# Two homes for lent rows, more rows lent, and half passes whose work on TensorE is reordered

## The chip, the core and the metric

The kernel runs on one core of one Trainium2 chip. The metric is the device time of one execution in microseconds (us). The engines are TensorE (PE in the profile; PEld is its weight load), VectorE (DVE), ScalarE (ACT), GpSimd (POOL) and SyncE (SP), each with its own stream of instructions. They meet only at semaphores: a wait stops everything behind it on the same engine.

## The reference

The input is 2048 samples with 26 fields of 8 indices each into a table of 125000 rows of 64 floats (256 bytes).

```
pooled = emb_table[x].sum(axis=2)            # 2048 x 26 x 64
feat = pooled.reshape(x.shape[0], -1)        # 2048 x 1664
for w1, b1, w2, b2 in three blocks:          # hidden widths 1024, 1024, 512
    h = relu(feat @ w1 + b1)
    feat = relu(h @ w2 + b2 + feat)
return sigmoid(feat @ lin_w + lin_b)
```

## The kernel before, in words

Everything is float32. The batch is cut into passes: seven WIDE ones of 256 samples (2 units of 128), one NARROW of 128, and two half passes (HALF) of 64 samples. The 1664 features are 13 chunks of 128 columns, a chunk being two fields.

**Gathering.** A fill is one field of one unit: 8 members (indices), each fetched for 128 samples by one indirect DMA of GpSimd (`column`, line 300). 52 fills make a WIDE pass. Fills of chunks 0 to 11 land in 12 slots of the tile `rows`; GpSimd refills a slot when VectorE has pooled what it held. Chunk 12 lands in the tile `shared`, which has a home for each unit and field. Of each of its fields four members are "lent": SP (field 0) and ACT (field 1) fetch their rows one by one, 32 row copies to a load, four loads to a member (lines 801 and 683). The indices of a pass are in `idx_a` (chunks 0 to 6) and `idx_b` (7 to 12), loaded by SP. In a half pass a partition has half of the members of a sample, so one fill of 8 gathers makes a chunk, and the matmul that turns it also adds the halves.

**Pooling.** VectorE sums the 8 members (line 363, in half passes line 358) and increments `fills_pooled`. TensorE turns the pooled chunk (`turn`), VectorE copies it to `feat` (line 376), and TensorE adds the chunk's product to the first layer's sums (`first_matrix`). Between the chunks of the later layers VectorE pools the first 19 fills of the next pass.

**Matrices.** The six weight matrices are cut into 12 pieces and stream through four slots, each piece in 4 DMAs by SP (line 760), which go out in between SP's row copies: a piece is loaded when the one in its slot has been used. In a WIDE or NARROW pass the weights are TensorE's stationary operand. In a half pass they are the moving one: the sums of a layer are made in two parts, copied (line 439, ACT 711), turned back by TensorE (line 596) and finished by VectorE and, in the last pass, ACT (lines 428 and 722). A layer with 13 chunks has one that fits in no pair, the odd one: its products had the weights stationary (line 585).

**Order of ACT's program.** `fetch(p)` waits until the homes of pass p-1 are pooled and issues the rows of pass p; then `finish(p-1)` waits for VectorE's copy of the logits, computes the sigmoid and stores. VectorE's `copy_logits(p)` waits for `prob_ready`, that is for ACT's sigmoid of pass p-1.

## Time and profile before

| | us |
|---|---|
| median of 3 runs | 4086.54 (4085.58 to 4087.01) |
| the profiled execution | 4085.37 |
| its span, first to last instruction | 4083.5 |
| GpSimd busy in it | 3023.9 (74%) |
| TensorE busy | 2169.5 (53%) |
| VectorE busy | 833.5 (20%) |

GpSimd's gathers show as busy for 0.94 us each; the time between two of them is called issue and isn't counted as busy. The granted TensorE clock is 0.783 of full speed in the mean. It is given as a share of full speed: 0.50 is 1.2 GHz and 1.00 is 2.4 GHz.

### The profile page before, as it was taken

The page shows a single profiled execution, that of the slowest core. Times are in us where ns is not written, and L with a number is a line of the kernel's source. Part 1 is how long each engine was busy: PE and PEld are TensorE (multiplying, and loading weights), DVE is VectorE, ACT ScalarE, POOL GpSimd, SP SyncE. Part 2 cuts the span into 40 slices and gives each one's busy share as a digit, 9 for nine tenths or more (in the row PEclk, how much of TensorE's full clock was granted, in tenths as well). Part 3 has the DMA queues.
Part 4 walks back from the last instruction along what each step waited for, and adds up shares of the span by engine and source line. Part 5 has one row for each costly group of instructions (what it writes and reads, how often), then busy time and mean ns, then how long its engine had stood idle before and what let it go on. Part 6 is the DMA issues. An engine that isn't in the chain of part 4 may idle for free.

```text
span 4083.5 us, 60206 instructions
## 1 busy us (share of the span) xinstructions
PE 2169.5 (53%) x9960; PEld 1751.2 (43%) x9960; DVE 833.5 (20%) x1468; ACT 23.9 (1%) x56; POOL 3023.9 (74%) x3210
## 2 busy tenths in 40 slices
PE   0031296513965139651496415954168531797987
PEld 0020185412854138530484304843157421685844
DVE  0011121211212122121221212212122111223331
ACT  0000000000000000000000000000000000000001
POOL 7777777777777777777777777777777777777771
PEclk9965598756987569775798757977589765898998
DMA  2332153431534325342253522444234442446895
GB/s 66 71 67 45 29 146 96 128 79 37 147 92 130 72 45 150 88 136 60 63 136 87 146 46 76 131 93 140 38 92 123 105 128 29 138 124 219 301 379 191
DMA packets 281807, 456.21 MB, mean 112 GB/s; under 512 B 95574, under 2 KB 128998, under 8 KB 281382
## 3 DMA queue, kind: packets, MB, share of 16 engines
q1 hardware_dynamic: 162112, 344.52, 27.4%
q0 software_dynamic: 102528, 105.19, 11.8%
q10 hardware_dynamic: 16742, 2.26, 1.9%
q14 instruction: 332, 2.72, 0.2%
q8 instruction: 93, 1.52, 0.2%
HBM read 451.66 MB, written 0.01 MB: 111 GB/s over the span
## 4 chain that ended last, share of the span: by engine, by line
POOL 53%; issue 20%; SPq 12%; PE 11%; DMA 3%; DVE 1%; POOLq 0%; DVEq 0%; ACT 0%
POOL rows L300 50%; SPq L801 9%; PE sums L632 6%; POOL shared L300 3%; SPq L277 2%; PE sums L543 2%; DMA weights<-in_w 1%; PE first_sum L530 1%; DMA rows<-in_emb_table,idx_b 1%; SPq L760 1%; DMA shared<-in_emb_table,idx_b 1%; PE first_sum L543 0%; DVE pooled L363 0%; PE sums L567 0%; PE first_sum L585 0%
## 5 line engine op out<-in xcount | busy, mean ns | idle before, releaser
L300 POOL DMA_INDIRECT rows<-in_emb_table,idx_a x1792 | 1691.0, 944 | 551.7 <-issue 546.8
L300 POOL DMA_INDIRECT rows<-in_emb_table,idx_b x1280 | 1207.7, 943 | 390.7 <-issue 387.6
L632 PE MATMUL sums<-hidden,weights 128*128 128x256 f32 (+1 forms) x4160 | 911.8, 380 | 177.7 <-DMA weights<-in_w 177.0
L632 PEld LDWEIGHTS sums<-hidden,weights 128*128 128x128 f32 x4160 | 772.4, 197 | 318.0 <-issue 214.4
L506 PE MATMUL turned<-ident,pooled 128*128 128x128 f32 x195 | 53.0, 367 | 1253.5 <-DVE pooled L363 1223.3
L363 DVE TENSOR_REDUCE pooled<-rows 128x64 f32<-128x512 f32 x360 | 363.3, 1017 | 1412.0 <-DMA rows<-in_emb_table,idx_b 1151.5
L530 PE MATMUL first_sum<-feat,weights 128*128 128x256 f32 (+1 forms) x1664 | 469.8, 450 | 297.2 <-DVE feat L376 220.3
L632 PE MATMUL sums<-feat,weights 128*128 128x256 f32 (+1 forms) x2496 | 539.6, 381 | 131.4 <-DMA weights<-in_w 131.4
L506 PEld LDWEIGHTS turned<-ident,pooled 128*128 128x128 f32 x195 | 28.9, 177 | 1276.8 <-DVE pooled L363 1239.3
L632 PEld LDWEIGHTS sums<-feat,weights 128*128 128x128 f32 x2496 | 470.4, 199 | 199.2 <-issue 136.1
L530 PEld LDWEIGHTS first_sum<-feat,weights 128*128 128x128 f32 x1664 | 377.4, 243 | 370.9 <-issue 119.6
L399 DVE SCALAR_TENSOR_TENSOR sums<-sums,vecs,feat 128x256 f32<-128x256 f32 (+1 forms) x312 | 148.5, 476 | 759.7 <-PE sums L632 750.8
L408 DVE TENSOR_SCALAR hidden<-sums,vecs 128x256 f32<-128x256 f32 (+1 forms) x96 | 44.8, 467 | 565.6 <-PE sums L632 560.5
L300 POOL DMA_INDIRECT shared<-in_emb_table,idx_b x132 | 124.5, 944 | 40.2 <-issue 39.6
L403 DVE TENSOR_SCALAR feat<-sums 128x256 f32<-128x256 f32 (+1 forms) x312 | 127.2, 408 | 10.7
L376 DVE COPY feat<-turned 128x256 f32<-128x256 f32 (+2 forms) x130 | 47.2, 365 | 222.7 <-PE turned L506 211.0
L645 PE MATMUL first_sum<-feat,vecs 128*1 128x256 f32 (+1 forms) x208 | 58.7, 370 | 0.9 <-DVE feat L403 0.2
L363 DVE TENSOR_REDUCE pooled<-shared 128x64 f32<-128x512 f32 x30 | 30.5, 1015 | 118.3 <-DMA shared<-in_emb_table,idx_b 105.6
L543 PE MATMUL sums<-weights,hidden 128*64 128x384 f32 x320 | 54.5, 491 | 0.0
L543 PE MATMUL first_sum<-weights,feat 128*64 128x512 f32 x104 | 35.8, 778 | 5.7 <-DVE feat L376 5.7
L543 PE MATMUL sums<-weights,feat 128*64 128x256 f32 (+1 forms) x416 | 34.7, 327 | 0.0
L439 DVE COPY hidden<-sums 64x384 f32<-64x384 f32 (+2 forms) x30 | 14.2, 473 | 92.4 <-PE sums L543 92.0
(48 smaller groups left out, 266.3 us busy)
## 6 DMA issues: line engine op xcount, KB each, us to landing
shared<-in_emb_table ACTq DMA_DIRECT2D x8192, 0.2 KB
shared<-in_emb_table SPq DMA_DIRECT2D x7680, 0.2 KB
weights<-in_w SPq DMA_DIRECT2D x140, 768.0 KB
weights<-in_w SPq DMA_DIRECT2D x70, 1024.0 KB
weights<-in_w SPq DMA_DIRECT2D x80, 896.0 KB
weights<-in_w SPq DMA_DIRECT2D x100, 384.0 KB
rows<-in_emb_table,idx_a POOLq DMA_INDIRECT x1792
weights<-in_w SPq DMA_DIRECT2D x50, 512.0 KB
```

Source lines behind the costliest of these rows:

```text
L277: _, vals = nc.values_load_multi_w_load_instructions(lent_at[f][n:n + 1, bass.ds(p * LOADED, LOADED)], engines=[engine], min_val=0, max_va ...
L300: return pool.indirect_dma_start(out=to[:, at * DIM:(at + 1) * DIM], out_offset=None, in_=table, in_offset=bass.IndirectOffsetOnAxis(ap=id ...
L363: nc.vector.tensor_reduce(out=pooled[:, g, u, f * DIM:(f + 1) * DIM], in_=source.rearrange("p (b d) -> p d b", b=BAG), axis=AX_X, op=ALU.a ...
L376: nc.vector.tensor_copy(feat[:, k - 1, 0:N], turned[:, (k - 1) % 2, 0:N]).then_inc(feat_copied, 1)
L399: nc.vector.scalar_tensor_tensor(out=total, in0=total, scalar=vecs[:, col:col + 1], in1=feat[:, m, 0:N], op0=ALU.add, op1=ALU.add).then_in ...
L403: nc.vector.tensor_scalar_max(feat[:, m, 0:N], total, 0.0).then_inc(feat_ready, 1)
L506: last = nc.tensor.transpose(turned[:, k % 2, u * P:(u + 1) * P], pooled[:, k, u, :], ident[:, :])
L530: last = nc.tensor.matmul(first_sum[:, m, 0:N], block_of(j, k, m), feat[:, k, 0:N], start=(k == 0 and m % PER_BANK == 0), stop=(k == CHUNK ...
L543: return nc.tensor.matmul(part_sum(i, x)[g * HALF_N:(g + 1) * HALF_N, 0:part.blocks * P], inputs[:, k, 0:HALF_N], weights[:, part.piece % ...
L632: last = nc.tensor.matmul(sums[:, bank, 0:N], block_of(j, k, m), inputs[:, k, 0:N], start=(k == 0), stop=(k == ROWS[i] - 1))
L645: last = nc.tensor.matmul(first_sum[0:1, 0, 0:N], vecs[:, col:col + 1], feat[:, k, 0:N], start=(k == 0), stop=(k == CHUNKS - 1))
L801: sp.dma_start(lent_home(u, 0, b, j * LOADED + s), row_of(at[s])).then_inc(sp_landed[u][j], 16)
```

## The change

- **Two homes.** In a WIDE pass unit 0 lends in chunk 7 with home 0, unit 1 in chunk 12 with home 1. So a home is free for the next pass in the middle or at the end of a pass, and ACT and SP begin the rows of the next pass then. NARROW uses home 0, the first half pass home 1, the last one home 0.
- **More is lent.** ACT has 5 members of unit 1's field instead of 4 (36 loads a WIDE pass for 32). The first half pass lends 2 and 3 members (was 0 and 2), the last 0 and 3 (was 0 and 2).
- **SP** puts its weight parts between shares 0.4 and 0.92 of its loads (was 0 to 0.75), and loads `idx_b` for the pass itself ahead of unit 1's rows. In its NARROW stage it issues the first half pass's rows too.
- **ACT's end** is fetch NARROW, fetch first half, finish last WIDE, fetch last half, finish NARROW, finish first half.
- **Half passes.** VectorE copies a chunk directly after it has pooled it. TensorE holds the products of chunks 7 to 11 until chunk 11 is turned, then does them and 12 residual additions, and then chunk 12. Each layer's two parts are turned back amid the products of the other part or of the next layer. The odd block's products have the weights moving, half of the inner chunks in each half of the partitions, and the turn back adds the two halves (`odd_products`).

```diff
-WIDE = Kind(2, 8, (4, 4))
-NARROW = Kind(1, 8, (4, 4))
-HALF = Kind(1, 4, (0, 2))
+WIDE = Kind(2, 8, ((0, 7), (1, 12)), ((4, 4), (4, 5)))
+NARROW = Kind(1, 8, ((0, 12),), ((4, 4),))
+HALVES = [Kind(1, 4, ((1, 12),), ((2, 3),)), Kind(1, 4, ((0, 12),), ((0, 3),))]
...
+            def odd_products(i, inputs, ks):
+                part = HALF_PARTS[i][0]
+                half = len(ks) // GROUPS
+                for n, j in product(range(half), range(GROUPS)):
+                    k = ks[j * half + n]
+                    last = nc.tensor.matmul(
+                        part_sum(i, 0)[j * HALF_N:(j + 1) * HALF_N, part.blocks * P:(part.blocks + 1) * P],
+                        inputs[:, k, 0:HALF_N], block_of(part.piece, k, part.odd),
+                        start=False, stop=(n == half - 1), skip_group_check=True)
...
+                for k in range(LASTK):
+                    turn(p, KINDS[p], k)
+                    if k < HELD:
+                        first_products(k)
+                for k in range(HELD, LASTK):
+                    first_products(k)
+                for x in range(2):
+                    residual(1, x, range(LASTK))
+                turn(p, KINDS[p], LASTK)
+                first_products(LASTK)
+                residual(1, 1, (LASTK,))
+                turn_back(p, 0, 0)
...
             def fetch(p, kind):
-                act.wait_ge(fills_pooled, BASE + fills_before(p))
-                act.sem_inc(act_fetch_begun, 1)
                 for n, (u, b, j) in enumerate(loads_of(kind, 1)):
+                    home, _ = kind.homes[u]
+                    if (b, j) == (0, 0):
+                        act.wait_ge(fills_pooled, home_freed(p, home, 1))
+                        act.sem_inc(act_fetch_begun, 1)
...
-            for p in range(WIDE_PASSES, PASSES):
-                fetch(p, KINDS[p])
-                finish(p - 1, KINDS[p - 1])
+            fetch(PASSES - 3, NARROW)
+            fetch(PASSES - 2, KINDS[-2])
+            finish(PASSES - 4, WIDE)
+            fetch(PASSES - 1, KINDS[-1])
+            finish(PASSES - 3, NARROW)
+            finish(PASSES - 2, KINDS[-2])
...
-                stage(p, WIDE, p + 1, p - 1, 0.75)
+                stage(p, WIDE, [(p, WIDE)], p - 1, 0.4, 0.92)
```

GpSimd, from the end of the WIDE passes' loop to the end of the program, first before and then after (the rows `shared` are homes; xN is the number of gathers):

```order
108 L300 DMA shared<-in_emb_table,idx_b 128x64 x16
...
111 L300 DMA rows<-in_emb_table,idx_a 128x64 x112
112 L300 DMA rows<-in_emb_table,idx_b 128x64 x80
113 L300 DMA shared<-in_emb_table,idx_b 128x64 x8
114 L300 DMA rows<-in_emb_table,idx_a 128x64 x56
115 L300 DMA rows<-in_emb_table,idx_b 128x64 x40
116 L300 DMA shared<-in_emb_table,idx_b 128x64 x6
117 L300 DMA rows<-in_emb_table,idx_a 128x64 x56
118 L300 DMA rows<-in_emb_table,idx_b 128x64 x40
119 L300 DMA shared<-in_emb_table,idx_b 128x64 x6
```

```order
68 L332 DMA shared<-in_emb_table,idx_b 128x64 x4
...
70 L332 DMA shared<-in_emb_table,idx_b 128x64 x4
...
112 L332 DMA shared<-in_emb_table,idx_b 128x64 x4
...
114 L332 DMA shared<-in_emb_table,idx_b 128x64 x3
...
119 L332 DMA shared<-in_emb_table,idx_b 128x64 x8
...
122 L332 DMA shared<-in_emb_table,idx_b 128x64 x3
...
125 L332 DMA shared<-in_emb_table,idx_b 128x64 x5
```

The 16 gathers into homes at the end of a WIDE pass are now 8 in chunk 7 and 7 in chunk 12; the half passes have 3 and 5 where they had 6 and 6.

ACT at the end of its rows, first before and then after (a TENSOR_LOAD and 32 row copies are one load; ACTIVATE prob is a finish):

```order
234 L694 ACTIVATE prob<-logits,head_bias 1x128 [waits logits_copied]
235 L698 DMA out<-prob 1x128 [waits prob_ready]
236 L277 TENSOR_LOAD lent_at [waits prob_stored,fills_pooled]
237 L683 DMA shared<-in_emb_table 1x256 x32
...
251 L683 DMA shared<-in_emb_table 1x256 x32
252 L694 ACTIVATE prob<-logits,head_bias 1x64 [waits logits_copied]
```

```order
261 L776 ACTIVATE prob<-logits,head_bias 1x256 [waits logits_copied]
262 L780 DMA out<-prob 1x256 [waits prob_ready]
263 L309 TENSOR_LOAD lent_at [waits prob_stored,fills_pooled]
264 L765 DMA shared<-in_emb_table 1x256 x32
...
286 L765 DMA shared<-in_emb_table 1x256 x32
287 L776 ACTIVATE prob<-logits,head_bias 1x128 [waits logits_copied]
288 L780 DMA out<-prob 1x128 [waits prob_ready]
289 L776 ACTIVATE prob<-logits,head_bias 1x64 [waits logits_copied,prob_stored]
```

Before, the NARROW pass's finish (1x128) stood ahead of the last pass's rows; now it stands behind them, and there are 12 loads for 8.

TensorE in the last pass from the last turns to the second layer, first before and then after:

```order
315 L502 MATMUL turned<-halves,pooled 128x64
316 L543 MATMUL first_sum<-weights,feat 64x512 x4
317 L502 MATMUL turned<-halves,pooled 128x64
318 L543 MATMUL first_sum<-weights,feat 64x512 x2
319 L596 MATMUL turned<-ident,hidden 128x128 x2
320 L596 MATMUL first_sum<-ident,hidden 128x128 x2
321 L567 MATMUL sums<-ident,feat 64x128 x12
322 L572 MATMUL first_sum<-feat,ident 128x64
323 L543 MATMUL sums<-weights,hidden 64x384 x16
324 L585 MATMUL first_sum<-hidden,weights 128x64 x8
```

```order
323 L536 MATMUL turned<-halves,pooled 128x64 x5
324 L572 MATMUL first_sum<-weights,feat 64x256 x20
325 L595 MATMUL sums<-ident,feat 64x128 x12
326 L536 MATMUL turned<-halves,pooled 128x64
327 L572 MATMUL first_sum<-weights,feat 64x256 x4
328 L595 MATMUL sums<-ident,feat 64x128
329 L619 MATMUL turned<-ident,hidden 128x128 x2
330 L572 MATMUL sums<-weights,hidden 64x384 x4
331 L619 MATMUL first_sum<-ident,hidden 128x128 x2
332 L572 MATMUL sums<-weights,hidden 64x384 x12
333 L584 MATMUL sums<-weights,hidden 64x128 x8
```

The residual additions (L567, now L595) went ahead of chunk 12's turn, the products of five chunks stand between the turns of chunks 11 and 12, and the second half's turn back stands inside the next layer's products. In the profile each of these float32 matmuls shows as two instructions.

## Rows read from the trace of the kernel before

**Rows 1.** The page's part 5: GpSimd's gathers | busy, mean of one | idle before.

```profile
L300 POOL DMA_INDIRECT rows<-in_emb_table,idx_a x1792 | 1691.0, 944 | 551.7 <-issue 546.8
L300 POOL DMA_INDIRECT rows<-in_emb_table,idx_b x1280 | 1207.7, 943 | 390.7 <-issue 387.6
...
L300 POOL DMA_INDIRECT shared<-in_emb_table,idx_b x132 | 124.5, 944 | 40.2 <-issue 39.6
```

**Rows 2.** Timeline of GpSimd: start us, us, instruction, idle before it.

```profile
3.97 1.10 POOL L300 DMA_INDIRECT rows<-in_emb_table,idx_a  x1 [2.50 <-issue]
5.37 0.94 POOL L300 DMA_INDIRECT rows<-in_emb_table,idx_a  x1 [0.30 <-issue]
...
3876.51 0.94 POOL L300 DMA_INDIRECT shared<-in_emb_table,idx_b  x1 [0.30 <-issue]
3880.27 0.94 POOL L300 DMA_INDIRECT rows<-in_emb_table,idx_a  x1 [2.82 <-DVE pooled L358]
...
4006.35 0.94 POOL L300 DMA_INDIRECT shared<-in_emb_table,idx_b  x1 [0.30 <-issue]
```

**Rows 3.** Timeline of ACT: its row copies (L683) by pass, and a finish.

```profile
421.18 10.31 ACTq L683 DMA_DIRECT2D shared<-in_emb_table  x32
...
508.19 433.45 ACTq L683 DMA_DIRECT2D shared<-in_emb_table  x1024
...
2506.28 430.11 ACTq L683 DMA_DIRECT2D shared<-in_emb_table  x1024
2936.42 1.28 ACT L694 ACT_TABLE_LOAD   x1 [495.00 <-issue]
...
3505.15 210.54 ACTq L683 DMA_DIRECT2D shared<-in_emb_table  x512
...
3759.79 101.35 ACTq L683 DMA_DIRECT2D shared<-in_emb_table  x256
...
3883.76 99.32 ACTq L683 DMA_DIRECT2D shared<-in_emb_table  x256
```

**Rows 4.** SP's timeline, with the last weight part for TensorE's wait at 785.8.

```profile
379.96 55.86 SPq L801 DMA_DIRECT2D shared<-in_emb_table  x142
...
766.04 19.79 DMA weights<-in_w
...
2874.78 86.59 SPq L801 DMA_DIRECT2D shared<-in_emb_table  x224
...
3873.06 0.34 SPq L746 DMA_DIRECT2D idx_a<-in_half_idx  x1
```

**Rows 5.** Timeline of VectorE at the start of the last pass.

```profile
3953.93 0.21 DVE L384 COPY logits<-first_sum 1x64 f32<-1x64 f32 x1 [0.43 <-PE first_sum L607]
...
3962.33 1.03 DVE L358 TENSOR_REDUCE pooled<-rows 128x128 f32<-128x512 f32 x1
```

**Rows 6.** Timeline of the last chunk: VectorE and TensorE.

```profile
4008.92 1.02 DVE L358 TENSOR_REDUCE pooled<-shared 128x128 f32<-128x512 f32 x1 [6.40 <-issue]
...
4013.04 1.98 PE L543 MATMUL first_sum<-weights,feat 128*64 128x512 f32 x4 [0.32 <-DVE feat L376]
...
4016.86 3.31 PE L567 MATMUL sums<-ident,feat 128*64 128x128 f32 x24
...
4020.72 5.58 PE L543 MATMUL sums<-weights,hidden 128*64 128x384 f32 x32
```

**Rows 7.** TensorE busy (x instructions), granted clock, DMA share, GB/s, in two stretches.

```profile
4020.00:4021.00 1.00, 1.00 (x5) 0.50 0.98 334
4021.00:4022.00 1.00, 1.00 (x8) 0.92 1.03 393
```

**Rows 8.** Timeline of the tail's layers and the final activation.

```profile
4026.23 2.00 PE L585 MATMUL first_sum<-hidden,weights 128*128 128x64 f32 x16
...
4033.47 0.44 PE L596 MATMUL turned<-ident,hidden 128*128 128x128 f32 x2
...
4034.94 11.45 PE L543 MATMUL sums<-weights,feat 128*64 128x256 f32 x104
...
4081.70 0.30 ACT L694 ACTIVATE prob<-first_sum,head_bias 1x64 f32<-1x64 f32 x1 [1.02 <-PE first_sum L607]
```

More of the change, by code:

```diff
@@ L169, in chunks_made, with landed_by @@
-    def chunks_made(i):
-        odd = HALF_LAYERS[i][1]
-        return ([] if odd is None else [(odd, None, None)]) + [
-            (chunk_of(part, t, j), j, n) for _, part, t, n in turns(i) for j in range(GROUPS)]
+        return before(p, lambda kind: len(in_slots(kind)) // SLOTS * BAG * 16)
+    def landed_by(p, of, home, f):
+        return before(p + 1, lambda kind: sum(of(kind, u, f) for u in range(kind.units)
+                                              if kind.homes[u][0] == home))
@@ new lines, in slot_freed @@
+    def slot_freed(p, kind, m):
+        if m >= SLOTS:
+            return fills_before(p) + (BASE + in_slots(kind)[m - SLOTS] + 1)
+        kind_before = KINDS[p - 1] if isinstance(p, int) and p else WIDE
+        return fills_before(p) + (BASE - len(fills(kind_before)) + in_slots(kind_before)[m - SLOTS] + 1)
+    HALF_N = samples_of(HALVES[0])
+    HALF_MEMBERS = HALVES[0].members
+    GROUPS = P // HALF_N
+    Part = namedtuple("Part", "piece first blocks odd end")
+    Turn = namedtuple("Turn", "i x t n chunks made")
@@ L818, in kind_after @@
[L818 to L819 removed]
+                            share = (2 * step + s // (LOADED // 2) + 1) / steps
+                            loaded = load_due(max(loaded, min(parts, int((share - first) / (last - first) * parts))))
+                    if kind is NARROW and (q, n) == (p, len(loads_of(of, 0)) - 1):
+                        load_second_half()
+                if not loads:
+                    load_second_half()
```

501 lines of the change are left out of this document (270 added, 231 removed).

## The prediction, made before the changed kernel was timed

> **What bounds the kernel now.** I read the page first: its groups of GpSimd (POOL) instructions, then GpSimd's timeline from end to end. The gathers of line 300 are 3204 (1792 + 1280 + 132), with 3023.2 us busy and 982.6 us idle in front of them, nearly all of it "issue" [rows 1]. That is 4005.8 / 3204 = 1.25 us for each, and the timeline shows them back to back from 3.97 to 4007.3 us [rows 2]. The one real gap is 2.5 us at 3880. So the time is: 4.0 us of start, 3204 gathers at 1.25 us, and a tail of 76.2 us from the end of the last gather to the end of the span (4083.5). TensorE, VectorE and the DMA engines are covered in the first part and count only in the tail. Against its own span the run took 1.9 us more (4085.4), and the median of the runs is another 1.2 above that (4086.5), so I add 3.0 to a span.
>
> **Fewer gathers.** A wide pass issued 48 x 8 + 4 x 4 = 400 gathers and now 399 (17 lent members for 16); seven of them save 7. The first half pass drops from 102 to 99, the last from 102 to 101. The sum is 11 x 1.25 = **13.7 us**, on the path as long as nothing else makes GpSimd wait.
>
> **The Trainium skill against this term.** The profile shows a wide pass with the 16 DMA engines busy 0.38 of the time on average, and 1.0 in parts of the half passes, yet the gathers keep their 1.25 us there too [rows 2]. The Trainium skill (page "Trainium Kernel Development and Optimization", Key Constraints) says that DMAs from SP, ACT and POOL share the same 16 engines, so that issuing from several saves only the sequencer's issue time. By it the term would be 0 if bytes were the limit; the rows say that issue is the limit, so I keep 13.7.
>
> **Who carries the lent rows.** ScalarE's queue (ACT) had 32 loads of 32 rows in a wide pass and now has 36. In the six later wide passes its row copies took from 430.1 to 433.5 us, with the value load of 2.3 us ahead of the first [rows 3]: on average 434.1 / 32 = 13.57 us a load. In the first pass the last of the 32 loads ended at 431.5 from a start of 6.1: 13.29 us. The plain code of the last three passes gives 13.30, 12.96 and 12.70 (210.5, 101.4 and 99.3 us for 16, 8 and 8, with the 2.3 us each). Finishing a pass (table load, activation, store) costs about 4.7 us, an estimate from the 1.28 us load and the gap to the next step. So ACT needs 36 x 13.57 + 4.7 = 493.2 us a pass where GpSimd needs 399 x 1.25 = 498.9. It holds, by 5.7 us, and it used to idle some 60. SP has 32 loads and 48 weight parts: 457 us before [rows 4], within 499. The deadlines are safe: two homes that are used at chunks 7 and 12 allow a fetch to start up to 290 us into the pass before.
>
> **A wait that this brings.** The new order of ACT's program is: rows of the narrow pass, of the first half pass, finish of the last wide pass, rows of the last half pass, and only then the finish of the narrow pass. VectorE may copy the first half pass's logits only after that finish (copy_logits waits for prob_ready), and all pooling of the last pass stands behind this copy. ACT's chain: 6.1 + 36 x 13.29 = 484.5; six passes of 493.2 give 3443.7; 16 loads at 13.30: 3656.5; 12 at 12.96: 3812.0; finish 3.4; 12 at 12.70: 3967.8; activation: **3968.5**. Before, this copy ran at 3953.9 without a wait [rows 5]. The first half pass's matrices, done at 3953.6 before, will be done some 10 us earlier, near 3943 (gathers and lent rows earlier, shorter layers), so VectorE and TensorE stand about 25 us.
>
> **Catching up.** Twelve chunks are then due. Now VectorE pools a chunk, waits for its turn and copies it before the next: 1.02 pooling, 0.13, 0.36 turn, 0.1, 0.23 copy, about 1.9 us a chunk (before 1.37, the pitch at 3962 [rows 5]). While TensorE is at its lower clock the first two cost about 3.05 (0.62 turn and 1.98 of products between). Seven chunks with products: 6.1 + 9.3 = 15.4; five turns alone, at the low clock again, about 2.15 each: 10.8. With 0.4 for the copy of logits: 26.6, so the held work starts at 3995.1. GpSimd ends at 4007.3 - 13.7, perhaps 2 later for the first item under "smaller places", and chunk 11 alone would have allowed a start near 3990. ACT's lateness thus costs about 5 us of the tail's gain.
>
> **The tail.** Before: last pooling at 4008.9, then chunk 11's products (left until then), turn, products of chunk 12 at 4013.0, residual additions of 3.31 us, and the second layer's products at 4020.7 [rows 6]. In the last pass products 7 to 11 and 12 residual additions are now held until chunk 11 has been turned: at the low clock 5 x 1.98 + 3.31 = 13.2 us, half of it at the high one. The granted clock stood at 0.50 until 4021 although TensorE was busy from 4010.1, and rose to 0.92 and 1.00 then [rows 7]. I take 4.5 us at the low clock and 4.4 at the high: 9 us, to 4004.1. Ends of this item: 6.6 (high throughout) and 13.2. Then 0.8 for turn and copy, and 1.85 for half of the products (0.54), copy (0.53), turn back (0.3), first activation (0.3) and the waits between: layer 1 starts at **4006.8**, where before it was 4020.7.
>
> From there to the final activation it was 4081.7 - 4020.7 = 61.0 us [rows 6, 8]. Changes: the odd chunk's 16 products took 2.00 us and are now 16 of 128 columns, at half of 11.45 / 104 each, 0.9 us; twice, and 0.6 for the small layer: -2.8. Turning back between layers stood open for some 4.4 us (4033.5 to 4034.9 is the longest) [rows 8]; now 26 turns go amid products, at about 0.18 each 4.7, and I allow 0.9 for waits behind them. The final copies and activations overlap with seven head products: -0.6. Residuals -0.6. Sum 61.0 - 2.6 = 58.4. End: 4006.8 + 58.4 + 1.8 (activation to the span's end) = **4067.0**, 16.5 us below 4083.5, and 4070 for the median. Without ACT's wait it would be 4065.
>
> **Smaller places.** (1) In the second wide pass SP starts its stage at 435.8 instead of 504, but weights only begin after 0.4 of its loads. The first weight piece for the next pass is then issued whole near 797 and lands 20 us later, as it did before [rows 4], at 816. GpSimd refills a slot only when the fill 12 slots earlier is pooled. TensorE's first product, 5 us, lets VectorE go on to fill 19, whose slot GpSimd wants at 502.9 + 319.6 = 822.5. I get 824: a stall of 2 us, with bounds 0 and 10; later passes are 40 us earlier each. (2) The 2.5 us gap at 3880 came from the last pass's index load, issued at 3873.1 [rows 4]. The narrow pass's own end moves by 13.7 us, since its lent rows are no longer late, and this load by about 9; I keep 1 to 2 us of gap. (3) No product of the tail waited for a weight DMA before; the layers start 14 us earlier, but their pieces are asked for by the same uses, so I put nothing there.
>
> **Rivals.** *ACT's finish decides even more.* At 13.62 us a load (the largest of the six passes) the finish comes at 3982, 13.5 us later, and every microsecond goes to the end: 4083. Four extra loads beside SP's constant issue speak for it; fewer weights per load against it. *Slower.* 216 loads in the wide passes multiply any price: 0.1 us a load is 21.6 us. At 13.9 us ACT needs 505 a pass, more than GpSimd, and the time is 4070 + 0.33 x 216 = 4141. It decides from 13.69 us a load (4070 + 25); against it, no pass showed over 13.62. *No wait.* If the loads in company cost 13.3 as in the first pass, the finish comes at 3910, VectorE is ready at 3943, and the time is 4065, or 4060 without the two stalls and with the high clock in the held work. *Held work does nothing.* If the clock stays low through it and falls after, 4.2 us more there and some 5 in layer 1: 4079. *The stall in pass 1 is 10 us*: it moves GpSimd's end to 4001, and the time to 4074.
>
> **How the numbers follow.** My forecast and its neighbourhood (4066 to 4077, the stall in pass 1 among it) 0.50; no wait (4058 to 4066) 0.21; ACT's late finish at 4078 to 4094: 0.13; clock low: 0.07; slower: 0.09. The range 4059 to 4085 leaves out 0.09 above, a few per cent of the late finish, and 0.05 below. A measurement of this kernel tells 0.2% (8.2 us) from no change: faster means below 4078.4, slower above 4094.7. Faster 0.76, same 0.15, slower 0.09.
>
> **What would show it.** Gathers 3193 at 1.25 us, with no wait over a few microseconds: the last ends near 3994. ACT's activation for the narrow pass directly after its last row copies, at 3968, and VectorE's copy of logits waiting about 25 us for it. Held products start near 3995 and layer 1 near 4007, 58 us before the final activation. If ACT's activation stands at 3950 or earlier, my longest term is wrong and the time is near 4062; if GpSimd waits in many passes, the sum falls.

## The result: half a per cent slower, and where it shows

| | before | after |
|---|---|---|
| median of 5 runs, us | 4086.54 (4084.75 to 4087.01) | 4107.74 (4099.27 to 4113.21) |
| the profiled execution / its span | 4085.37 / 4083.5 | 4108.49 / 4106.6 |
| end of the last gather | 4007.3 | 4026.3 |
| from there to the end of the span | 76.2 | 80.3 |

The ratio is 1.0051 (95% interval 1.0040 to 1.0063). The forecast was 4070 with a range up to 4085, so sign and range both missed. The span is 39.6 us longer than the 4067.0 of the forecast: 30.7 of them ahead of the end of the last gather (forecast 3995.6) and 8.9 behind it (80.3 for 71.4).

**GpSimd.** Its two largest kinds of wait in the kernel after, and every gather of its timeline with more than 0.7 us of idle time ahead of it, with the last gather behind them:

```profile
POOL rows L332 <- issue: 933.3, 3050, 2.5
POOL rows L332 <- DVE pooled L396: 39.1, 20, 23.8
```

```profile
3.97 1.10 POOL L332 DMA_INDIRECT rows<-in_emb_table,idx_a  x1 [2.50 <-issue]
...
685.78 0.94 POOL L332 DMA_INDIRECT rows<-in_emb_table,idx_a  x1 [23.78 <-DVE pooled L396]
...
697.00 0.94 POOL L332 DMA_INDIRECT rows<-in_emb_table,idx_a  x1 [1.55 <-DVE pooled L396]
...
827.52 0.94 POOL L332 DMA_INDIRECT rows<-in_emb_table,idx_b  x1 [0.93 <-DVE pooled L396]
...
839.74 0.94 POOL L332 DMA_INDIRECT rows<-in_emb_table,idx_b  x1 [2.53 <-DVE pooled L396]
...
855.18 0.94 POOL L332 DMA_INDIRECT rows<-in_emb_table,idx_b  x1 [5.75 <-DVE pooled L396]
...
3900.48 0.94 POOL L332 DMA_INDIRECT rows<-in_emb_table,idx_a  x1 [2.35 <-DVE pooled L391]
...
4025.39 0.94 POOL L332 DMA_INDIRECT shared<-in_emb_table,idx_b  x1 [0.30 <-issue]
```

The 3193 gathers went at 1.25 us, as those of [rows 2] did. Five of the gaps lie between 662 and 856 us; without the usual 0.30 each they make 33.0 us, 24.7 in the two before 700 us and 8.3 in the three behind 820. Before, there was none there. The saved 11 gathers (13.7 us) are in the sum, and the stall is 2.4 times as large.

**Who stops GpSimd there.** TensorE's waits from 500 to 1000 us in the kernel after, its row at the end of the longest, VectorE's row behind it, and SP's timeline ahead of it:

```profile
PE sums L713 <- DMA weights<-in_w: 109.7, 3, 97.2
```

```profile
675.16 25.18 PE L713 MATMUL sums<-feat,weights 128*128 128x256 f32 x104 [97.17 <-DMA weights<-in_w]
```

```profile
683.55 0.48 DVE L441 TENSOR_SCALAR hidden<-sums,vecs 128x256 f32<-128x256 f32 x1 [104.56 <-PE sums L713]
683.95 1.02 DVE L396 TENSOR_REDUCE pooled<-rows 128x64 f32<-128x512 f32 x1
```

```profile
435.46 0.40 SPq L839 DMA_DIRECT2D idx_a<-in_r_x  x1
438.35 183.54 SPq L896 DMA_DIRECT2D shared<-in_emb_table  x432
621.95 4.17 SPq L847 DMA_DIRECT2D weights<-in_w  x2
626.22 13.13 SPq L896 DMA_DIRECT2D shared<-in_emb_table  x16
639.40 0.40 SPq L847 DMA_DIRECT2D weights<-in_w  x1
642.12 12.51 SPq L896 DMA_DIRECT2D shared<-in_emb_table  x16
654.68 0.41 SPq L847 DMA_DIRECT2D weights<-in_w  x1
```

TensorE wanted its next piece at 675.16 - 97.17 = 578.0. SP was in the middle of 432 row copies and issued its first weight part at 621.95, since the parts now start at share 0.4 of its loads. Four parts make a piece, and the fourth was issued at 654.68, so it was whole only at 675. VectorE, which pools the next pass between the layers, stood for 104.6 us, no slot came free, and GpSimd ran out of slots. Before, the same stage of SP had its first weight part out at 514.30:

```profile
508.70 5.55 SPq L801 DMA_DIRECT2D shared<-in_emb_table  x16
514.30 0.40 SPq L760 DMA_DIRECT2D weights<-in_w  x1
514.79 5.13 SPq L801 DMA_DIRECT2D shared<-in_emb_table  x16
```

and TensorE's longest wait from 500 to 1000 us was 16.0 us (49.5 in five waits). The chain repeats weakly: 57.3 us of TensorE's waits for weights between 1000 and 1500, 31.9 and 9.9 in the next two windows of 500, with no stall of GpSimd.

**The end.** ACT's finish of the narrow pass, and VectorE's rows that answer to [rows 5]:

```profile
4006.20 0.40 ACT L776 ACTIVATE prob<-logits,head_bias 1x128 f32<-1x128 f32 x1 [157.82 <-issue]
```

```profile
4006.70 0.21 DVE L417 COPY logits<-first_sum 1x64 f32<-1x64 f32 x1 [28.09 <-ACT prob L776]
...
4008.61 0.23 DVE L459 COPY feat<-turned 128x64 f32<-128x64 f32 x1 [0.78 <-PE turned L536]
...
4011.52 0.23 DVE L459 COPY feat<-turned 128x64 f32<-128x64 f32 x1 [1.75 <-PE turned L536]
```

VectorE stood 28.1 us for ACT's finish, which came at 4006.2 and not at 3968.5. Then the 12 chunks follow at 2.91 us with products between and 1.93 without, with the granted clock at 0.50 all the way from 4006 to 4036. ACT leads the chain that ended last, from the page (of before it was POOL 53%):

```profile
ACTq 79%; issue 16%; DMA 3%; PE 2%; DVE 0%; ACT 0%; DVEq 0%
```

Where ACT's time went is seen in its timeline at the end of the first pass, and in the chain of waits there:

```profile
975.97 1.28 ACT L776 ACT_TABLE_LOAD   x1 [975.83 <-issue]
977.26 0.51 ACT L776 ACTIVATE prob<-logits,head_bias 1x256 f32<-1x256 f32 x1
977.93 0.26 ACTq L780 DMA_DIRECT2D out<-prob  x1
999.31 0.78 ACTq L765 DMA_DIRECT2D shared<-in_emb_table  x2
```

```profile
977.93 14.36 DMA out<-prob
```

From the table load to the next row copy it is 23.3 us, where the forecast had 4.7 and a value load of 2.3. The store takes 14.36 us (17.14 a pass later, and 19.0 to 20.9 in the four passes after that), and ACT waits for it directly behind it. From the last row copy of a pass to the next value load it was 21.1 to 27.6 us in the six finishes inside the loop. From here to the rows of the narrow pass (3491.77) ACT took 498.5 us for each of five passes in the mean (491.6 to 501.5), not 493.2. The row copies themselves were quicker than forecast: 471.4 + 2.3 us for 36 loads is 13.16 a load, not 13.57.

**The tail behind that** answers to [rows 6 to 8]. TensorE, and its busy time, granted clock, DMA share and GB/s in two stretches:

```profile
4036.62 7.35 PE L572 MATMUL first_sum<-weights,feat 128*64 128x256 f32 x40
4043.80 1.69 PE L595 MATMUL sums<-ident,feat 128*64 128x128 f32 x24
4045.42 0.43 PE L536 MATMUL turned<-halves,pooled 128*128 128x64 f32 x2
...
4048.21 1.51 PE L572 MATMUL sums<-weights,hidden 128*64 128x384 f32 x8 [0.36 <-DVE hidden L479]
...
4053.94 1.04 PE L584 MATMUL sums<-weights,hidden 128*64 128x128 f32 x16
```

```profile
4036.00:4042.00 6.00, 6.00 (x28) 3.62 (x30) 1.27 (x2) 0.00 (x0) 0.00 (x0) 0.50 0.54 204
4042.00:4044.00 2.00, 2.00 (x21) 1.28 (x20) 0.00 (x0) 0.00 (x0) 0.00 (x0) 0.91 0.00 0
```

The held work took 7.35 + 1.69 = 9.0 us, the clock rose from 0.50 (1.2 GHz) to the upper level inside it, layer 1 started 2.7 us later, and the final activation stood at 4104.84, 56.6 us after layer 1 (61.0 before).

### The profile page after: what moved, and what is told of

It reads as the page before. It is cut to its first block, busy times and chain, and to the rows that moved or that the text cites. A ratio compares the mean times of both kernels' runs of the same rounds, so it can differ in the third digit from the quotient of the medians.

```text
span 4106.6 us, 63458 instructions
## 1 busy us (share of the span) xinstructions
PE 2118.1 (52%) x10076; PEld 1723.6 (42%) x10076; DVE 836.8 (20%) x1471; ACT 24.4 (1%) x57; POOL 3013.6 (73%) x3199
## 4 chain that ended last, share of the span: by engine, by line
ACTq 79%; issue 16%; DMA 3%; PE 2%; DVE 0%; ACT 0%; DVEq 0%
ACTq L765 62%; ACTq L309 16%; DMA out<-prob 3%; PE sums L572 1%; PE first_sum L572 1%; PE turned L536 0%; DVE pooled L391 0%; PE sums L595 0%; ACT prob L776 0%; PE turned L619 0%; ACTq L752 0%; PE sums L584 0%; PE first_sum L619 0%; DVE feat L459 0%; ACTq L749 0%
## 5 line engine op out<-in xcount | busy, mean ns | idle before, releaser
L713 PE MATMUL sums<-hidden,weights 128*128 128x256 f32 (+1 forms) x4160 | 878.7, 371 | 32.6 <-DMA weights<-in_w 32.6
L713 PEld LDWEIGHTS sums<-hidden,weights 128*128 128x128 f32 x4160 | 751.2, 192 | 159.9 <-issue 67.0
L713 PE MATMUL sums<-feat,weights 128*128 128x256 f32 (+1 forms) x2496 | 522.7, 372 | 176.2 <-DMA weights<-in_w 176.2
L713 PEld LDWEIGHTS sums<-feat,weights 128*128 128x128 f32 x2496 | 458.1, 194 | 238.9 <-issue 179.3
L332 POOL DMA_INDIRECT shared<-in_emb_table,idx_b x121 | 114.2, 944 | 36.9 <-issue 36.9
L409 DVE COPY feat<-turned 128x256 f32<-128x256 f32 (+1 forms) x104 | 41.3, 401 | 146.6 <-PE turned L540 146.6
L572 PE MATMUL first_sum<-weights,feat 128*64 128x256 f32 x208 | 42.0, 562 | 5.1 <-DVE feat L459 5.1
L536 PE MATMUL turned<-halves,pooled 128*128 128x64 f32 x52 | 16.9, 425 | 40.2 <-DVE pooled L391 40.2
```

The lines of the kernel that those rows point to most:

```text
L332: return pool.indirect_dma_start(out=to[:, at * DIM:(at + 1) * DIM], out_offset=None, in_=table, in_offset=bass.IndirectOffsetOnAxis(ap=id ...
L572: last = nc.tensor.matmul(part_sum(i, x)[j * HALF_N:(j + 1) * HALF_N, 0:part.blocks * P], inputs[:, k, 0:HALF_N], weights[:, piece % WSLOT ...
L713: last = nc.tensor.matmul(sums[:, bank, 0:N], block_of(j, k, m), inputs[:, k, 0:N], start=(k == 0), stop=(k == ROWS[i] - 1))
```

## Experiments

All ratios are to the kernel before, measured beside it on the same chip. e1 to e4 ran on one chip, e5 to e8 on a second, e9 to e11 on a third and e12 on a fourth. "Tail" is from the end of the last gather to the end of the profiled span. On the chip of the first four runs the kernel before had a median of 4094.58 us (one execution at 4085.49, the other 24 at 4093.15 to 4095.59), on the others 4085.26 to 4086.39, so microseconds are compared inside a profile, and kernels by their ratios.

| run | ratio (95%) | span | last gather ends | tail |
|---|---|---|---|---|
| after | 1.0051 (1.0040 to 1.0063) | 4106.6 | 4026.3 | 80.3 |
| e1_logits | 1.0017 (1.0008 to 1.0027) | 4092.0 | 4025.5 | 66.5 |
| e2_weights | 1.0092 (1.0072 to 1.0112) | 4115.7 | 4013.1 | 102.6 |
| e3_both | 1.0012 (1.0001 to 1.0024) | 4085.4 | 4018.6 | 66.8 |
| e4_store | 1.0015 (1.0005 to 1.0024) | 4102.6 | 4035.8 | 66.8 |
| e5_all | 0.9997 (0.9988 to 1.0006) | 4083.2 | 4017.6 | 65.6 |
| e6_store_only | 1.0025 (1.0015 to 1.0035) | 4095.7 | 4029.1 | 66.6 |
| e7_halves_only | 0.9975 (0.9965 to 0.9984) | 4074.2 | 4008.5 | 65.7 |
| e8_no_hold | 0.9995 (0.9986 to 1.0005) | 4082.5 | 4018.5 | 64.0 |
| e9_narrow_weights | 0.9966 (0.9953 to 0.9979) | 4073.1 | 4006.3 | 66.8 |
| e10_nw_no_hold | 0.9961 (0.9948 to 0.9974) | 4066.6 | 4002.7 | 63.9 |
| e11_nw_old_store | 1.0035 (1.0023 to 1.0047) | 4080.3 | 4003.9 | 76.4 |
| e12_idx_own | 0.9940 (0.9926 to 0.9953) | 4061.4 | 3993.4 | 68.0 |

The profiled executions of e1, e2, e3 and e11 were at the low end of their runs (4093.86 for a median of 4101.63, 4117.54 for 4129.66, 4087.27 for 4101.83, 4082.16 for 4101.26): their rows tell mechanisms, their ratios the price.

### Is it ACT's finish, and is it the weights?

**e1_logits: VectorE need not wait for ACT's finish.**

```diff
+        logits_b = sb("logits_b", [1, HALF_N])
...
-                dve.wait_ge(prob_ready, p + 1)
+                if isinstance(p, int) and p == PASSES - 2:
+                    to = logits_b
+                else:
+                    dve.wait_ge(prob_ready, p + 1)
+                    to = logits
```

> One edit: the first half pass's logits go to a tile of their own, so VectorE's copy of them no longer waits for ACT's sigmoid of the narrow pass (28.1 us in the changed kernel). Theory A (two causes stand one behind the other at the end: ACT's late finish at 4006, and behind it GpSimd's last gather at 4026, late by 33 us from the second wide pass's weights): the copy moves to about 3979, GpSimd's end stays at 4026, held products start near 4023, end of span 4097, 9 us less. Rival B (ACT's finish alone is the cause of the loss): about 4066. Rival C (the tail is bound by something else): no change.

ACT's finish of the narrow pass came at 4003.0, as late as in the changed kernel, but VectorE copied at 3977.4 with nothing to wait for. The tail fell from 80.3 to 66.5 us, so the logits wait cost 13.8 us in the changed kernel, and the ratios differ by as much (1.0051 and 1.0017 are 13.9 us apart). Theory A had 9 us. The stall of GpSimd stayed (22.2 us the longest gap, behind a wait of TensorE for weights of 94.8 us).

**e2_weights: SP's weights from share 0.2.**

```diff
-                stage(p, WIDE, [(p, WIDE)], p - 1, 0.4, 0.92)
+                stage(p, WIDE, [(p, WIDE)], p - 1, 0.2, 0.8)
```

> One edit: in the wide passes SP places its weight parts between shares 0.2 and 0.8 of its loads, not 0.4 and 0.92. Theory A: TensorE's wait of 97 us for the first piece in the second wide pass goes, GpSimd's 33 us of stalls with it, its last gather ends at 3993 to 3995; but ACT's chain of row copies and stores is untouched, its finish of the narrow pass stays near 4006, and the span stays at 4103 to 4107. Rival D (the weights are the whole loss): 4070 or less, and ACT's finish comes earlier too, since it waited for homes.

The stall in the second wide pass is gone: TensorE's longest wait from 500 to 1000 us is 17.7 us. Two other waits took its place. GpSimd's only gap but the first, and VectorE's copy:

```profile
3763.59 0.94 POOL L332 DMA_INDIRECT rows<-in_emb_table,idx_a  x1 [21.97 <-DMA idx_a<-in_half_idx]
```

```profile
4016.72 0.21 DVE L417 COPY logits<-first_sum 1x64 f32<-1x64 f32 x1 [57.82 <-ACT prob L776]
```

GpSimd is 13 us earlier, ACT's finish (4016.2) 10 us later, so the wait for it doubled and costs 102.6 - 66.8 = 35.8 us of tail beside e3, the same kernel without that wait. Theory A was right in the stall and wrong in both its times: the last gather ended at 4013.1 for 3993 to 3995, the span at 4115.7 for 4103 to 4107. A stall that goes shows the one that it covered: this is the slowest kernel of all. The first row is a wait that neither theory had: SP loads the first half pass's indices behind all 24 loads and 48 weight parts of its narrow stage, and GpSimd wanted them at 3742.

**e3_both**, both edits together.

> Both edits: own tile for the first half pass's logits, weight parts between 0.2 and 0.8. Theory A: GpSimd ends at 3993 to 3995, nothing waits for ACT's finish, the span is about 4061 to 4064 and the time 4064 to 4067, below the kernel before by 0.5%. If a third cause is left (ACT's last rows landing late, at 4006, which the pooling of the last chunk needs), the span stays at 4088 to 4094: the last rows of ACT land at 4006 to 4008, 14 us behind GpSimd's end.

The tail is 66.8 us again and the second wide pass has no stall, but GpSimd stood 19.2 us at 3768.7 for the same indices. Ratio 1.0012: two of three causes removed, and still no gain. Theory A had left that wait out, so its span of 4061 to 4064 was missed by 21 us.

**e4_store: e2 and ACT's wait for its store moved**, so that it meets the wait only ahead of the next sigmoid.

```diff
+                act.wait_ge(prob_stored, p * 16 + 16)
                 nc.scalar.activation(prob[:, 0:N], total, ACT.Sigmoid,
...
-                act.wait_ge(prob_stored, p * 16 + 16)
```

> Weight parts between 0.2 and 0.8, and ACT waits for a pass's store of its probabilities only ahead of the next sigmoid, not directly behind the store. Theory A (in the changed kernel ACT's wide pass is 474 us of loads and some 24 us of finish, of which 14 to 17 us is the wait for the store): ACT gains some 18 us a pass, its finish of the narrow pass comes near 3890 to 3900, well before the first half pass's matrices are done, and the span is 4061 to 4064. Rival E (ACT is held by its 36 loads or by the homes, not by the store): the finish stays at 4000 or later and the span above 4095.

ACT's finish of the narrow pass moved from 4016.2 in e2 to 3929.8, 30 us later than theory A had it, and VectorE's copy did not wait for it (tail 66.8). The wait for the half pass's indices grew to 36.1 us (3785.9), and took it all: the span is 4102.6 for a forecast 4061 to 4064.

### All at once, and one part alone

**e5_all: the edits of e1, e2 and e4, and the half pass's indices after four of its loads.**

```diff
+                    if kind is NARROW and q > p and n == 3:
+                        load_next_idx()
...
-                if not (isinstance(p, int) and p == PASSES - 1):
-                    sp.wait_ge(fills_pooled, fills_before(p) + (BASE + IDX_HALF * len(fills(kind)) // CHUNKS))
-                    load_idx(p + 1, KINDS[p + 1] if isinstance(p, int) else WIDE, 0)
+                if kind is not NARROW and not (isinstance(p, int) and p == PASSES - 1):
+                    load_next_idx()
```

> Four repairs together on the changed kernel: weight parts between shares 0.2 and 0.8 of SP's loads, a logits tile of its own for the first half pass, ACT's wait for its store moved ahead of its next sigmoid, and the index load for the first half pass issued after four loads of that pass's rows instead of after all. Theory (three waits, each behind an issue order, and nothing else, took the gain): no wait of GpSimd over 3 us besides the index gap of about 2.4 us, the last of 3193 gathers ends at 3994 to 3998, the tail from there is 66.8 us as in the three runs that had no logits wait, span 4061 to 4066, ratio to the kernel before 0.994 to 0.996. Rival (every wait removed is replaced by another, since SP's and ACT's queues have no slack with 17 lent members): some wait of 10 us or more stands on GpSimd or in the tail, span 4075 or more, ratio 0.998 or more. If the cost of the store is what puts ACT late, its last-row waits are gone too: the rows for the narrow pass's finish end before 3935.

The rival's ratio and span came out: 0.9997 and 4083.2. Its reason, queues without slack for 17 lent members, did not: e12 below has the same members and runs at 0.9940. The whole timeline of GpSimd has one gap left besides the start, and TensorE one long wait ahead of it:

```profile
3891.82 0.94 POOL L333 DMA_INDIRECT rows<-in_emb_table,idx_a  x1 [26.64 <-DMA idx_a<-in_half_idx]
```

```profile
3600.82 4.35 PE L718 MATMUL sums<-feat,weights 128*128 128x256 f32 x11 [34.03 <-DMA weights<-in_w]
```

```profile
3871.84 0.28 DVE L422 COPY logits<-first_sum 1x128 f32<-1x128 f32 x1 [0.47 <-PE first_sum L731]
```

These are the last pass's indices. SP may load them when seven chunks of the first half pass are pooled, and VectorE pools these behind the narrow pass's layers, which ended at 3871.8. They were late because TensorE stood 34 us for a weight piece at 3566.8: the narrow stage of SP has its own shares, 0.6 to 0.98, and its first weight part went out at 3553.

**e6_store_only**: the changed kernel with the store's wait moved, and nothing else.

> The changed kernel with one edit: ACT waits for its store ahead of its next sigmoid, not directly behind the store. Theory: ACT gains 14 to 19 us a pass, its sigmoid of the narrow pass comes before 3950, VectorE's copy of the first half pass's logits waits for nothing; GpSimd's stall of some 33 us in the second wide pass stays, since weights are issued as before. So the span is like that of the run with a logits tile of its own, 4090 to 4094, ratio 1.000 to 1.002. Rival (ACT's queue is bound by its row copies and the store's wait only hides in that): the sigmoid stays later than 3980, the logits wait stays above 10 us and the ratio above 1.003. A second rival: ACT's earlier rows put more load on the DMA engines in the second wide pass, and the stall grows past 40 us.

ACT finished the narrow pass at 3932.3, 74 us earlier, and VectorE's wait for it went (tail 66.6). GpSimd's gaps between 660 and 860 us stayed and add up to 34 us. So ACT was late by the store's wait, not by its rows. The ratio, 1.0025, and the span, 4095.7, are just above what the theory gave.

**e7_halves_only: only the half passes' new order**, with homes, lent members (3204 gathers), SP and ACT as in the kernel before, but for a pass's second index load, which stands at the start of its own stage of SP.

```diff
-WIDE = Kind(2, 8, ((0, 7), (1, 12)), ((4, 4), (4, 5)))
+WIDE = Kind(2, 8, ((0, 12), (1, 12)), ((4, 4), (4, 4)))
-HALVES = [Kind(1, 4, ((1, 12),), ((2, 3),)), Kind(1, 4, ((0, 12),), ((0, 3),))]
+HALVES = [Kind(1, 4, ((0, 12),), ((0, 2),)), Kind(1, 4, ((0, 12),), ((0, 2),))]
...
-                stage(p, WIDE, [(p, WIDE)], p - 1, 0.4, 0.92)
+                stage(p, WIDE, [(p, WIDE)], p - 1, 0, 0.75)
-            stage(PASSES - 3, NARROW, [(PASSES - 3, NARROW), (PASSES - 2, KINDS[-2])], PASSES - 4, 0.6, 0.98)
+            stage(PASSES - 3, NARROW, [(PASSES - 3, NARROW)], PASSES - 4, 0, 1)
```

> The half passes' new order alone (held products, turns back amid other products, odd products with moving weights, copy directly after pooling), with the homes at chunk 12, the number of lent members, ACT's and SP's order as in the kernel before. 3204 gathers. Theory (this part gains about 9 to 10 us in the tail and costs nothing elsewhere): last gather ends at 4006 to 4008, the tail from there is 66.5 to 67.5 us where it was 76.2 before, span 4073 to 4076, ratio 0.997 to 0.998. Rival (the shorter tail seen so far came from the homes or from weights that were ready earlier): tail over 72 us, ratio above 0.999.

The theory holds, a little off in its parts: the last gather ends at 4008.5 (1.3 later than before, behind an index gap of 3.7, and 0.5 above the theory), the tail is 65.7 for 76.2 (66.5 to 67.5 in the theory), the ratio 0.9975. Of the tail's 10.5 us 6.2 lie ahead of layer 1 (7.2 us from the last gather's end to its start, 13.4 before), and 4.3 between layer 1 and the final activation (56.6 for 61.0), where turns back go amid products and the odd products have the weights moving. This half of the change is worth 10 us by itself. The other half, with its SP and ACT order, turned that into a loss of 21.

**e8_no_hold**: e5 without held products.

```diff
-    HELD = PIECES[1][1]
+    HELD = CHUNKS - 1
```

> As the run with all four repairs, but no products are held: each turn of chunks 7 to 11 in the half passes is followed by its product. Theory of the prediction (held work raises the clock before the first layer, and costs what is put off): held work took 9 us, of which five products; without it chunk 11's own product, the 12 residual additions (3.3 us) remain behind the last gather, but the clock rises later, as before at about layer 1. The two about balance: tail 64 to 70 us, within 3 us of the run with held products. Rival A (holding is what shortens the tail): tail 70 us or more. Rival B (holding costs): tail 63 or less, and the kernel without it is the faster one.

0.9995 for 0.9997, and the tail is 64.0 for 65.6: the two can't be told apart by the timed runs, and the profile puts holding 1.6 us behind. TensorE in the two around the last turns, first without holding, then with it:

```profile
4017.60 2.87 PE L600 MATMUL sums<-ident,feat 128*64 128x128 f32 x24
4021.31 0.43 PE L541 MATMUL turned<-halves,pooled 128*128 128x64 f32 x2 [0.84 <-DVE pooled L392]
```

```profile
4014.66 5.85 PE L577 MATMUL first_sum<-weights,feat 128*64 128x256 f32 x40
4020.34 1.69 PE L600 MATMUL sums<-ident,feat 128*64 128x128 f32 x24
4021.97 0.43 PE L541 MATMUL turned<-halves,pooled 128*128 128x64 f32 x2
```

Without holding TensorE waits 0.84 us for the last chunk's rows: it had done all else by then. With holding it is TensorE that is late. The clock rises in both, at 1.00 from 4018 with the held work and from 4020 without it. So the tail's gain does not come from holding. What both have and the kernel before had not, ahead of layer 1: the residual additions ahead of the last turn instead of behind it [rows 6], and copies that directly follow the pooling.

### Following the next wait

**e9_narrow_weights**: e5, and the narrow stage's weights earlier.

```diff
-            stage(PASSES - 3, NARROW, [(PASSES - 3, NARROW), (PASSES - 2, KINDS[-2])], PASSES - 4, 0.6, 0.98)
+            stage(PASSES - 3, NARROW, [(PASSES - 3, NARROW), (PASSES - 2, KINDS[-2])], PASSES - 4, 0.4, 0.98)
```

> The run with all four repairs, and SP's weight parts of the narrow stage between shares 0.4 and 0.98 of its loads instead of 0.6 and 0.98. In the run before, TensorE waited 34.0 us for a weight piece in the last wide pass, the narrow pass's layers ended at 3871.6, and GpSimd stood 26.6 us for the last pass's indices, which SP may only load when VectorE has pooled seven chunks of the first half pass, behind those layers. Theory (that wait of TensorE is the cause): it shrinks to 10 us or less, the narrow pass ends at 3862 or earlier, GpSimd waits at most 8 us there, the last gather ends at 3993 to 3999, the tail is 65.5 us, the span 4059 to 4065 and the ratio 0.994 to 0.996. Rival (the rows of the narrow or the half pass, pushed back behind the weights, come late instead, or another wait of 10 us or more appears): span 4072 or more.

TensorE's waits for weights from 3000 to 3880 fell to 13.4 us in three, the narrow pass ended at 3861.7, and the ratio went from 0.9997 to 0.9966. The profiled execution still had gaps of 4.7 (indices of the narrow pass, 3636) and 11.0 us (3880.5), so the last gather was 7 us later than the theory had it. The cause holds, as TensorE's wait fell below 10 us and the time with it. The rest of the theory missed: GpSimd waited 11.0 us for 8 at most, and span and ratio (4073.1 and 0.9966) are the rival's, which asked for 4072 or more and another wait of 10 us.

**e10_nw_no_hold**: e9 without held products.

> As the run with the narrow stage's weights from share 0.4, and no products are held in the half passes. In the pair measured already the version without held products had a tail of 64.0 us from the end of the last gather against 65.6. Theory (the held work is TensorE's bound there, the row's arrival the other one's): a span 1 to 2.5 us below that of the version with held products, 4057 to 4063. Rival (the clock, high in the held work, pays for it when VectorE comes earlier to the end): within 0.5 us or slower.

The tail is 63.9 for 66.8, and the 4.7 us gap did not show, so the span is 6.5 lower, yet 3.6 above the theory's 4063, as GpSimd still stood 11.8 us for the last pass's indices; the ratios, 0.9961 and 0.9966, do not tell the two kernels apart.

**e11_nw_old_store**: e9 with ACT's wait directly behind its store again.

> As the run with the narrow stage's weights from share 0.4, but ACT waits for its store directly behind it, as in the changed kernel. Theory (the store's 14 to 17 us a pass matter only through the logits wait and through ACT's last rows): the narrow pass's sigmoid comes at 3995 to 4020 instead of near 3929, the rows of the last pass are up to 8 us late for VectorE at its end, and the span is 0 to 8 us above the version with the moved wait. Rival (ACT's lateness also holds back the narrow or first half pass): span 10 us or more above.

The ratio is 1.0035 for 0.9966, 28 us: far more than the 0 to 8 of the theory, and in the rival's place (10 or more), though the profile has only a trace of its mechanism: VectorE's copy of the narrow pass's logits waited 4.5 us for ACT (3857.9). The difference of the two profiled spans, 7 us, is within the theory. ACT's sigmoid came at 4014.9, and VectorE waited for the last lent rows:

```profile
DVE pooled L392 <- DMA shared<-in_emb_table: 13.4, 1, 13.4
```

The tail is 9.6 us longer for it (76.4 for 66.8) while the last gather ended 2.4 us sooner, which accounts for those 7 us (4080.3 and 4073.1). What makes the median another 19 us longer than this low execution was not profiled and stays open: two of the six executions took 4082.2 and 4087.8 us, the other four 4098.9 to 4105.5. What is shown is that by the medians the place of this one wait decides between a gain and a loss.

**e12_idx_own**: e10, and the last pass's first indices in the unused second unit of `idx_a`, loaded together with the half pass's.

```diff
+                    if part == 0 and p == PASSES - 1:
+                        at_u, done = 1, idx_last_loaded
...
                         load_next_idx()
+                        load_idx(PASSES - 1, KINDS[-1], 0)
```

> The version without held products and with the narrow stage's weights from share 0.4, and one more edit: the last pass's first indices have a place of their own (the second unit's part of the tile) and are loaded together with those of the first half pass. In the version without this edit GpSimd stood 11.8 us for them at 3876.9, and VectorE copied the first half pass's logits at 3959.8 and had the 12 waiting chunks of the last pass to catch up on. Theory (TensorE's chain narrow, half, last pass is the next bound): GpSimd's wait goes and its last gather ends near 3991, but only 4 to 6 of the 11.8 us reach the end: the 12 chunks at 2.9 us each from 3960 end at 3995, chunk 12 is turned near 4000, span 4060 to 4063, ratio 0.9935 to 0.995. Rival (the gathers are still the bound): all 11.8 us arrive, span 4055 or less. Second rival (GpSimd then waits for a slot or for the second indices instead, or SP's two index loads delay rows): no gain, span 4065 or more.

It has 3193 gathers, the last begun at 3992.47, and its gaps besides the start are one of 2.3 us. The median is 4060.91 us (4060.36 to 4063.5), the ratio 0.9940 (0.9926 to 0.9953): the lowest here, though its interval still touches that of e10 (0.9948 to 0.9974). Of the 11.8 us that GpSimd had waited 5.2 reach the end by the two profiled spans, and some 8.6 by the two ratios. TensorE finishes the half pass before it (logits copied at 3960.9) and then has 12 chunks to do, at 2.91 us each. Its rows at the end of them, and VectorE's pooling of the last chunk:

```profile
3995.64 1.98 PE L582 MATMUL first_sum<-weights,feat 128*64 128x256 f32 x8 [0.32 <-DVE feat L469]
3997.40 2.61 PE L605 MATMUL sums<-ident,feat 128*64 128x128 f32 x24
4000.14 0.44 PE L546 MATMUL turned<-halves,pooled 128*128 128x64 f32 x2
```

```profile
3999.04 1.04 DVE L397 TENSOR_REDUCE pooled<-shared 128x128 f32<-128x512 f32 x1 [3.45 <-DMA shared<-in_emb_table,idx_b]
```

Two bounds meet here: TensorE was done with its additions at 4000.0, and VectorE, which had waited 3.45 us for the last gathered rows, with its pooling at 4000.1. So neither the gathers nor TensorE alone is the next bound.

## Why the prediction was wrong, step by step

**"Fewer gathers", 13.7 us: right.** 3193 gathers (3204 in e7) at 1.25 us in every run, also where the DMA engines were busiest (a share of 1.04 from 3966 to 3972 us in the kernel before). In e12 the last gather ends at 3993.4, 13.9 us before the 4007.3 of the kernel before, and e12's ratio is 0.0035 or 14 us below that of e7, which lends as the kernel before does. By the rule of the Trainium skill weighed there ("Trainium Kernel Development and Optimization", Key Constraints: DMAs from all three queues run on the same 16 engines) the term would have been 0 had bytes been the limit; the 1.25 us at a share of 1.04 say that they were not.

**"Smaller places (1)", the stall in the second wide pass, 2 us with bounds 0 and 10: the first step that failed.** It measured 33.0 us. At the place that was worked out, 822.5, the gaps make 8.3 us, within the bounds; the other 24.7 stand at 662 to 697, which the prediction did not look at. Both go with TensorE's long wait: e2 and e3 have neither. I followed the piece that the next pass wants near 797 us and the slot wanted at 822.5. The place that mattered came 220 us earlier: the finished pass's own remaining layers, which want their pieces one by one from SP's first load on. "Weights only begin after 0.4 of its loads" was in the text, and 0.4 of 32 loads at 13.6 us from 438 on gives some 610 us, beside pieces that went out at 514 in the kernel before. That sum was never made. e2 and e3 show the cause (shares 0.2 to 0.8: no stall), and e5 and e9 show the same mistake again in the narrow stage (34 us of TensorE, 12.7 us of the time by their ratios). For the next pass's first piece, which the prediction did work out, TensorE waited 3.9 us (847).

**"Finishing a pass costs about 4.7 us": the second step that failed.** From the last row copy to the next value load it measured 21.1 to 27.6 us in the wide passes, the store with 14.4 to 20.9 of it. In the profile of before ACT's finish ended in a wait for a free home, so no row there showed the wait for the store by itself; the estimate took the length of the issue for the length of the wait, and should have had an upper bound from that hidden stretch. The loads' own term was 13.57 us for 13.16, which gave back 14.8 us a wide pass; together ACT's finish came 37.7 us later than forecast.

**"A wait that this brings": the mechanism was right, the size not.** VectorE waited 28.1 us for ACT's finish at the forecast place (about 25 forecast), but VectorE was ready at 3978.6 for a forecast 3943 and ACT at 4006.2 for 3968.5. The cost in the tail was 13.8 us for 5; 3.3 of it is the next step. That VectorE's 28 us look like the forecast's 25 is chance: GpSimd's stall had moved the other side of the wait by as much. e2 takes that cover away and has 57.8.

**"Catching up", 26.6 us: mis-sized.** It measured 29.9, from the copy of the logits at 4006.7 to the held work at 4036.6. The copy and the seven chunks with products took 19.4 us for 15.8, since only two of the seven were counted at the lower clock and the granted clock stood at 0.50 through all of them; in the kernel before it was 1.00 from 3960 to 3966, in the same place. The five turns alone took 10.5 us for 10.8.

**"The tail": right in its sizes.** Held work 9 us forecast and 9.0 measured; 2.7 us from there to layer 1 and 2.7; 58.4 from layer 1 to the final activation and 56.6, the odd chunk's products 0.9 and 1.04. (The changes listed for the 58.4 sum to 2.8 us and not 2.6, so it should read 58.2.) Without ACT's wait the forecast came to 66.4 us behind the last gather, and the runs without it have 65.6 to 66.8 (e1, e3 to e7). But its reason was partly wrong: holding products gives nothing (e8), though the clock rises in it as forecast.

**The rivals.** "ACT's finish decides even more" had the right engine but a price of at most 13.5 us (216 loads at 0.05 us more are 10.8), from loads that were slower; the loads were quicker. "Slower" had ACT's loads at 13.9 us, also refuted. No case had the stall above 10 us, and none had two waits that cover one another, which is what the changed kernel is: 33 us of stall, 28 of logits wait, and an index load behind SP's whole stage that cost nothing until the first went (22 us in e2, 36 in e4). The range was too narrow since its bounds were put around the waits I had worked out, not around the stages that had been reordered.

**Settled and open.** Settled: where SP's shares begin in both kinds of stage, ACT's wait for its store, a logits tile of its own for the first half pass, and the place of two index loads, together with products that are not held, turn 1.0051 into 0.9940, with homes and lent members as in the change. Not settled: what lengthens e11's median over its profile, why the store takes three to over four times as long inside the loop, and the shares of the residual additions' place, the quick copies, the turns back and the odd products in the tail's 10.5 us, which were not tried apart.

## What to carry to other kernels

Where a change gives "weights go out from share x of the loads", work out the clock time of that share and set beside it the time at which each consumer wants its first piece, for the pass that is finishing as well as the next. Give a wait for a store its own bound if the profile of before only shows the wait behind which it hid. When one of several waits goes and the time does not fall, look for the wait that it covered: each queue that does two engines' errands in one order (here SP's rows, weights and indices) is a place for the next one.

## What the runs showed of the hardware

The same store of 256 results took 14.4 to 20.9 us six times in the wide passes' loop, and 4.73 us for the last wide pass behind the loop (e2: 12.1 to 20.8, and 4.12); why it is longer in the loop was not tried. The chain of waits of the changed kernel:

```profile
1472.74 17.14 DMA out<-prob
...
2470.75 20.85 DMA out<-prob
...
3848.40 4.73 DMA out<-prob
```

SP issued 16 row copies in 5.1 to 5.6 us while its weight parts were well spaced, but in 13.13 and 12.51 us right behind the first late ones (626 and 642 us). The first weight parts of the narrow stage show it too (16 row copies in 15.27 us at 3565 in e5, in 13.79 at 3505 in e9, behind the first three parts of each), those of the kernel before at 514 do not (5.13). What makes the difference was not tried.
